# Taking one step out of a skewed pipeline of expert blocks, and moving the down product behind the up product

### What is the reference?

```python
top_idx = jnp.argmax(logits, axis=-1)
top_score = jax.nn.sigmoid(jnp.max(logits, axis=-1))
def body(acc, ew):
    g, u, d, e = ew
    w = jnp.where(top_idx == e, top_score, 0.0)[:, None]
    xe = xf * w
    hmid = jax.nn.silu(xe @ g) * (xe @ u)
    return (acc + hmid @ d, None)
routed, _ = jax.lax.scan(body, jnp.zeros_like(xf), (gate_w, up_w, down_w, jnp.arange(E)))
shared = jax.nn.silu(xf @ sh_gate) * (xf @ sh_up) @ sh_down
```

### Which lines change?

The down product of a block moves from the step s = j + 3 to s = j + 2, and within the step from behind the gate product to behind the up product. TensorE's loop has 17 steps instead of 18. ScalarE's copy to `block_out` moves up by one step as well. VectorE, GpSimd and the DMA queues keep their instructions and their order, and no wait on a semaphore is dropped.

```diff
--- before.py
+++ after.py
@@ -645,7 +645,7 @@
             for k in range(1, 2 * FC):
                 shared_silu(k)
 
-            for s in range(BLOCKS + 2):
+            for s in range(BLOCKS + 1):
                 j = s
                 if j < BLOCKS:
                     act.wait_ge(gate_mm, j + 1)
@@ -653,7 +653,7 @@
                         act.wait_ge(hmid_ready, j - 1)
                     nc.scalar.activation(silu[:, j % 2], bank[2 + j % 2][:, 0:FF], ACT.Silu,
                                          scale=block_rows[:, j, P:P + 1]).then_inc(silu_done, 1)
-                j = s - 2
+                j = s - 1
                 if j >= 0:
                     act.wait_ge(down_mm, j + 1)
                     nc.scalar.copy(block_out[:, j, :], bank[7][:, 0:P]).then_inc(block_out_ready, 1)
@@ -919,7 +919,7 @@
                 expert_index[0:1, :], engines=[mybir.EngineType.PE], min_val=0, max_val=E - 1,
                 skip_runtime_bounds_check_because="the kernel takes the minimum with E - 1 of a count")
 
-            for s in range(BLOCKS + 3):
+            for s in range(BLOCKS + 2):
                 j = s
                 if j < BLOCKS:
                     pe.wait_ge(rows_in[j], 16)
@@ -935,17 +935,8 @@
                         pe.wait_ge(sh_silu_done, 2 * FC)
                     mm(bank[2 + j % 2][:, 0:FF], rowsT[:, j % 2], gu_sb[:, bass.ds(expert_of[j], 1), 0:FF],
                        start=True, stop=True).then_inc(gate_mm, 1)
-                j = s - 3
+                j = s - 2
                 if j >= 0:
-                    pe.wait_ge(hmidT_ready, j + 1)
-                    if j >= 1:
-                        pe.wait_ge(block_out_ready, j)
-                    for ch in range(FC):
-                        last = mm(bank[7][:, 0:P], hmidT[:, j % 2, P * ch:P * ch + P],
-                                  down_sb[:, bass.ds(expert_of[j], 1), ch, :], start=(ch == 0), stop=(ch == FC - 1))
-                    last.then_inc(down_mm, 1)
-                j = s - 2
-                if 0 <= j < BLOCKS:
                     pe.wait_ge(hmid_ready, j + 1)
                     if j == 0:
                         pe.wait_ge(base_ready, 2)
@@ -961,6 +952,15 @@
                         pe.wait_ge(hmid_ready, j - 1)
                     mm(bank[4 + j % 2][:, 0:FF], rowsT[:, j % 2], gu_sb[:, bass.ds(expert_of[j], 1), FF:2 * FF],
                        start=True, stop=True).then_inc(up_mm, 1)
+                j = s - 2
+                if j >= 0:
+                    pe.wait_ge(hmidT_ready, j + 1)
+                    if j >= 1:
+                        pe.wait_ge(block_out_ready, j)
+                    for ch in range(FC):
+                        last = mm(bank[7][:, 0:P], hmidT[:, j % 2, P * ch:P * ch + P],
+                                  down_sb[:, bass.ds(expert_of[j], 1), ch, :], start=(ch == 0), stop=(ch == FC - 1))
+                    last.then_inc(down_mm, 1)
 
         @block.vector
         def _(dve):
```

### Where does the old version spend its time?

One profiled execution on the slowest core, in us unless ns is written; L12 is line 12 of the kernel. 1 busy time (PEld: TensorE's weight loads), 2 busy tenths in 40 slices (PEclk: granted clock), 3 DMA queues, 4 the chain that ended last, 5 costly groups with the idle time before them and its releaser, 6 DMA issues.

```text
span 225.7 us, 7268 instructions
## 1 busy us (share of the span) xinstructions
PE 166.8 (74%) x2345; PEld 131.0 (58%) x2347; DVE 160.3 (71%) x558; ACT 97.2 (43%) x262; POOL 134.1 (59%) x290
## 2 busy tenths in 40 slices
PE   1426666666666666659989999999999997999920
PEld 1325555555555555547646677667667675899820
DVE  1776666666666666674698999999989683777610
ACT  4660000000000000014979999999994620444400
POOL 7253333333333333358738889999996660388884
PEclk9999999999999999999999999999999999999995
DMA  5694699999990000000000000000000113754343
GB/s 140 218 406 72 36 35 35 140 185 183 178 160 16 0 0 0 0 0 6 1 0 0 3 0 0 3 0 4 1 3 0 47 49 94 156 58 39 35 37 30
DMA packets 19597, 13.39 MB, mean 59 GB/s; under 512 B 1536, under 2 KB 19200, under 8 KB 19328
## 3 DMA queue, kind: packets, MB, share of 16 engines
q1 hardware_dynamic: 16640, 11.44, 30.5%
q0 software_dynamic: 2416, 1.52, 5.5%
q10 hardware_dynamic: 528, 0.26, 0.4%
HBM read 6.45 MB, written 7.75 MB: 63 GB/s over the span
## 4 chain that ended last, share of the span: by engine, by line
PE 40%; issue 27%; POOL 16%; POOLq 4%; DVE 4%; DMA 4%; ACT 1%; SPq 1%; DVEq 0%; ACTq 0%
PE bank L721 12%; PE bank L732 6%; POOL u_diff L412 3%; POOL u_now L410 3%; PE bank L944 3%; POOL u_diff L414 3%; PE bank L936 3%; PE bank L747 3%; POOL u_prev L419 3%; PE bank L962 3%; POOL out_dram L522 2%; DMA slot_rows_dram<-rows,slot 2%; PE bank L697 2%; POOLq L408 2%; PE bank L955 1%
## 5 line engine op out<-in xcount | busy, mean ns | idle before, releaser
L480 POOL TENSOR_TENSOR probsT<-probsT 128x512 f16<-128x512 f32 x32 | 37.1, 1161 | 6.9 <-ACT probsT L310 6.7
L682 PE MATMUL bank<-inv,kr 128*128 128x1 bf16 (+1 forms) x744 | 24.9, 166 | 21.3 <-DVE inv L1025 17.0
L552 ACT ACTIVATE moved_each<-bank 128x8 f32<-128x8 f32 x31 | 5.5, 177 | 75.2 <-PE bank L691 75.2
L682 PEld LDWEIGHTS bank<-inv,kr 128*128 128x128 bf16 x744 | 22.3, 104 | 23.9 <-DVE inv L1025 19.6
L310 ACT ACTIVATE probsT<-bank 128x512 f16<-128x512 f32 x64 | 34.8, 610 | 0.0
L721 PE MATMUL bank<-kT_head,qT_group 128*128 128x512 f32 x64 | 33.6, 610 | 0.6 <-DVE shifted L1071 0.6
L410 POOL TENSOR_TENSOR u_now<-r_sb,inv 128x8 f32<-128x8 f32 x31 | 7.2, 231 | 44.9 <-DVE inv L1025 40.1
L522 POOL DMA_INDIRECT out_dram<-block_out,block_rows x15 | 23.3, 1556 | 14.0 <-ACT block_out L659 10.7
L732 PEld LDWEIGHTS bank<-ident,probs 128*128 128x128 f32 x128 | 15.8, 141 | 16.5 <-issue 10.7
L1020 DVE TENSOR_TENSOR_SCAN sums<-bank,floor 128x32 f32<-128x32 f32 x62 | 13.8, 223 | 15.2 <-PE bank L682 15.2
L682 PE MATMUL bank<-inv,kcT 128*128 128x1 bf16 (+1 forms) x744 | 24.3, 166 | 0.0
(11 more groups left out here) (187 smaller groups left out, 347.5 us busy)
## 6 DMA issues: line engine op xcount, KB each, us to landing
slot_rows_dram<-block_rows SPq DMA_DIRECT2D x8, 520.0 KB, 13.3
gu_sb<-gate_up_dram SPq DMA_DIRECT2D x1, 2304.0 KB, 10.3
down_sb<-down_dram SPq DMA_DIRECT2D x1, 1152.0 KB, 12.5
block_rows<-slot_rows_dram SPq DMA_DIRECT2D x15, 65.0 KB, 2.1
out_dram<-zero_row_dram SPq DMA_DIRECT2D x1, 960.0 KB, 36.7
out_dram<-y_sb SPq DMA_DIRECT2D x2, 256.0 KB, 2.4
slot_rows_dram<-block_rows SPq DMA_DIRECT2D x1, 455.0 KB, 11.4
x_sb<-x_dram SPq DMA_DIRECT2D x1, 256.0 KB, 3.7
```

The costliest lines, as they stand in the source:

```text
L480: g.tensor_tensor(probsT16[:, t % RING, 1], probsT[:, t % RING], probsT16[:, t % RING, 0], ALU.subtract).then_inc(split_done, 1)
L682: last = mm(out[:, COLS * b:COLS * b + PARTS - k], upper(matrix[:, k, b, :]), upper(inv[:, side, 0:PARTS - k, b:b + 1]).rearrange("p k b - ...
```

### What were the times without the change?

| what | us |
|---|---|
| median of 3 runs | 228.03 (227.8 to 228.18) |
| profiled execution, its own time | 227.8 |
| its span in the profile | 225.7 |
| first of the 15 scatters on GpSimd starts | 195.29 |
| last of them starts | 221.34 |
| one full step of TensorE in the block loop (209.62 to 211.26) | 1.64 |
| first down product starts on TensorE | 193.60 |
| last copy to `block_out` on ScalarE, start and duration | 216.87, 0.27 |

### Did it help?

Change in run time: +0.68%.

| | us |
|---|---|
| before, median of 5 runs | 228.03 (227.51 to 228.18) |
| changed, median of 5 runs | 229.22 (229.03 to 229.61) |
| ratio, 95% interval | 1.0068 (1.004 to 1.0097) |
| changed, timed again: median of 5 runs, before beside it 227.48 | 229.75; ratio 1.0099 (1.008 to 1.0117) |
| profiled execution, changed: time, span | 229.4, 227.3 |

The kernel became slower, by 1.19 us in the first timing and by 2.27 us in the second; the intervals overlap between 1.008 and 1.0097, which is 1.8 to 2.2 us. The 20 executions of the changed kernel on record with the first timing, of which its median takes five, lie between 228.17 and 230.62 us, with a median of 229.50.

What follows compares the result with a forecast made beforehand. GpSimd's 1.86 us scatters bounded the kernel before; TensorE's 2.07 us step would bound it after. TensorE's steps, down product, copy and handover put the last scatter near 222.9 instead of 221.34, adding 1.55: 229.6 us, range 228.7 to 230.3.

Steps and rivals of the forecast that it cites:

- The main cause: In TensorE's block loop, the down product waits in the same step for VectorE's 0.42 us copy, previously hidden.
- GpSimd set the end before: In the block loop before, GpSimd's scatters, 1.86 us each, set the end, against TensorE's step of 1.64 us.
- The step of 2.07 us: TensorE's full step in the new order: 1.53 us from the drain, plus row transpose 0.11 and gate product 0.43.
- The end of TensorE's work: At the end of TensorE's block loop, the last down product starts at 221.71 us.
- The step taken off the drain: At the end of the block loop, handing each output over one step earlier takes one step off the drain.
- The sum: TensorE's loop: first down product at 193.38, twelve steps 24.84, then 1.96 and 1.53 us, last down product at 221.71.
- The other side: Loop step below 1.86 us: GpSimd stays bound, end up to 0.4 us earlier, 227.7; faster 0.07, within 0.2% 0.08.
- The last scatter: At the loop's end on GpSimd, it starts near 222.9 us instead of 221.34, after some 0.2 us of handing over.

### Why was the prediction right?

The prediction was 229.6 us, range 228.7 to 230.3, slower at 0.85. Measured were 229.22 and, in a second timing, 229.75 us, with 228.03 and 227.48 before. That 229.75 lies so near is in part luck: beside the forecast, the kernel before was 0.55 us faster there and the growth 0.72 us larger, and the two nearly cancel.

**The main cause.** The down product now waits, in each step, for VectorE's copy of the hidden rows that TensorE has just transposed. Before, the row transpose (0.11 us) and the gate product (0.43 us) stood between and covered that copy. TensorE's step grew from 1.64 to 2.07 us, and so passed the 1.85 us that GpSimd needs for a scatter. With the copy cut from 256 columns to 2 (from the third block on) in the changed order, the step fell to 1.81 us and the time to 226.93 us beside 227.63 before (ratio 0.9967); the same cut in the old order changed nothing clear of the noise (227.38 beside 227.48). With the down product moved between row transpose and gate product, so that one piece of 0.11 us covered the copy, the step was 1.97 us and the time 228.08 us beside 227.63.

**GpSimd set the end before.** Predicted from its scatters, 1.86 us apart against TensorE's step of 1.64. Right: with scatters of 32 rows in place of 128, the old order fell from 227.63 to 223.48 us.

**The step of 2.07 us.** It was put together from rows of the kernel before: its drain already ran transposes, up product, copy and down product in the new order, 1.53 us from one pair of transposes to the next, and the two pieces that a full step has besides take 0.11 and 0.43. The trace of the changed kernel shows 2.07. The Trainium skill, in PSUM — Partial Sum Buffer, section Engine vs sequencer instructions, says that matmuls start and complete in program order. The trace agrees: the row transpose and the gate product of the next step had nothing to wait for (the gate product's input was ready at 212.90), and still stood behind the down product, which started only at 213.71, 0.57 us after the start of the copy (213.14).

**The end of TensorE's work.** Predicted: the last down product starts 221.71 - 189.63 = 32.08 us after the loop's first row transpose. Measured: 221.34 - 189.25 = 32.09.

**The step taken off the drain brought nothing.** The prediction said that handing each output over one step earlier takes one step off the drain. From the last row transpose to the last down product it is 216.12 - 211.09 = 5.03 us before and 221.34 - 216.32 = 5.02 us after: there is one step less, but the steps are longer. Gained was only 0.22 us at the start, where the first down product comes 3.75 us after the first row transpose and came 3.97 us before. The sum had this right, since it was laid out from durations.

**The other side.** Had the step stayed under the scatters' 1.86 us, the end was said to come up to 0.4 us earlier. With the short copy in the changed order the step did stay under it, and the last scatter came 0.10 us earlier in the trace.

**The last scatter was mis-sized.** The sum let it start some 0.2 us after the last block output, as if GpSimd were free (where it is free, in the middle of the changed loop, it takes 0.27 us). But in the drain TensorE's step shrinks to 1.53 us, under a scatter's 1.85, so GpSimd is behind once more: the scatter before started at 221.09, and the last one at 222.95, 0.60 us after its output was ready (222.35). The end moved by 1.99 us in the trace, not 1.55. The second timing, 2.27 us (1.8 to 2.7 by its interval), holds the 1.99 and not the 1.55; the first, 1.19 us (0.9 to 2.2), holds both. That the first median lies below the forecast is therefore no sign of a cheaper loop.

**Where 3.6 us of TensorE's loss went.** Its loop grew by 5.59 us. Before, the last output had waited 221.34 - 217.14 = 4.20 us for GpSimd; now it waits 0.60 us. So 5.59 - 4.20 + 0.60 = 1.99 us reach the end. With the small scatters, the two orders stand 5.38 us apart (223.48 and 228.86 us; 4.99 us of it in the traces of the loop): with most of the queue at GpSimd gone, the loss comes out nearly whole.

**What wasn't settled.** With the copy of 2 columns in the changed order the median came out 0.7 us below the kernel before. The one trace of it is of an execution of 227.57 us, so it can't show where the rest went. The changed kernel's growth, 1.19 us in one timing and 2.27 in the other, is known no better than the two intervals say.

### What carries over to other kernels?

One step less of skew in a software pipeline (blocks worked on one stage apart) can save latency once, here 0.22 us, and pays each step for whatever wait the skew had covered. Lay the new order out with durations from a stretch where it already runs, such as the drain, and compare the new step with that of the next-slowest engine: up to there a longer step costs nothing, beyond it each step costs the difference, once the slower engine's backlog is worked off (here after three scatters). Then follow the last items through the downstream engine one at a time, since in the drain the bound can change hands once more.

### What did the runs show of the hardware?

- A scatter's time hardly depends on its rows: 1.55 us for 128 rows and 1.31 us for 32, so 96 rows of 512 bytes cost 0.24 us of GpSimd's time, 2.5 ns each. A straight line through these two points, an estimate, leaves about 1.2 us for a scatter whatever its rows, which was what I had not expected. The Trainium skill, in DMA: Bandwidth & Descriptors, section Anatomy of one DMA — SWDGE (gpsimd) path, says that many descriptors can be emitted before their added cost shows; here the added cost of 96 rows shows, but is small beside the 1.31 us at 32 rows.
- VectorE's copy out of PSUM takes 0.42 us for 256 columns and 0.16 us for 2, so 254 columns account for 0.26 us, and most of the 0.16 us that is left can't be the columns' share.
- A down product that TensorE had to wait for took 0.54 us until the next matmul on TensorE started (219.81 to 220.35), and 0.45 us where it didn't wait (213.16 to 213.61 in the drain of the kernel before): beside the wait itself, 0.09 us more. The weight loads of the four matmuls start with the wait's end (219.81), where without a wait they began 0.10 us ahead of the matmuls (213.06 against 213.16).
